# Last layer of a four-layer kernel: gate transposes ahead of the shared products, square root ahead of the weight rounding

## The edit

In the head of the stage ScalarE now takes a square root of a constant into a scratch column first, then the square root of the variances, and only then rounds the weights (`w_hi`) and copies the spread matrix. In the tail TensorE transposes the gates of blocks 0 and 1 first, and the two sets of shared products, the four first spreads and the last two transposes follow in a new order. VectorE makes `gate_lo` of blocks 2 and 3 after the first block's multiplications instead of ahead of them.

```diff
             @block.vector (tail)
-                for q in range(NB):
+                def split_gate(q):
                     dve.wait_ge(s["gate_hi_ready"], q + 1)
                     nc.vector.tensor_tensor(gate_lo[:, q, :], ps_t[0:E, :] if q % 2 == 0 else ps_r[0:E, :],
                                             gate_hi[:, q, :], ALU.subtract).then_inc(s["gate_lo_ready"], 1)
+                split_gate(0)
+                split_gate(1)
                 for b in range(NB + 1):
+                    if b == 1:
+                        split_gate(2)
+                        split_gate(3)
             @block.scalar
+                nc.scalar.activation(warm[:], c("ones")[:, 0:1], ACT.Sqrt)
+                stats_on_scalar(act)
                 act.wait_ge(weights_loaded, 16)
                 nc.scalar.copy(split.w_hi[:], weights[:, 0:2 * NF * P]).then_inc(s["w_hi_ready"], 1)
                 nc.scalar.copy(spread[:], c("spread")[0:E, :]).then_inc(s["spread_ready"], 1)
-                stats_on_scalar(act)
             @block.tensor
-                shared(0)
-                shared(1)
-                pe.wait_ge(s["gate_ready"], 1)
-                for q in range(NB):
+                def turn_gate(q):
                     if q >= 2:
                         pe.wait_ge(s["gate_lo_ready"], q - 1)
                     for k in range(4):
                         dst = ps_t if q % 2 == 0 else ps_r
                         mm = nc.tensor.transpose(dst[0:E, P * k:P * k + P], gate[:, 4 * q + k, :], ident)
                     mm.then_inc(s["gateT_ps_ready"], 1)
-                pe.wait_ge(s["spread_ready"], 1)
-                pe.wait_ge(s["act_ready"], NB * NF)
...
-                for f in range(NR):
-                    spread_gate(0, f)
+                pe.wait_ge(s["gate_ready"], 1)
+                turn_gate(0)
+                turn_gate(1)
+                shared(0)
+                pe.wait_ge(s["spread_ready"], 1)
+                pe.wait_ge(s["act_ready"], NB * NF)
+                spread_gate(0, 0)
+                spread_gate(0, 1)
+                shared(1)
+                spread_gate(0, 2)
+                spread_gate(0, 3)
+                turn_gate(2)
+                turn_gate(3)
                 for b in range(NB):
                     down(b)
```

More of the change, by code:

```diff
@@ L1433, in grouped_experts @@
         spread = sb(f"{tag}_spread", [E, NR * P], F32R)
+        warm = sb(f"{tag}_warm", [P, 1])
         gate_hi = sb(f"{tag}_gate_hi", [E, NB, 512], F32R)
```

## What the kernel has to compute

```python
x = x + _L3_ffn_ref(_layernorm(x), ...)        # the last line of the whole computation

def _L3_ffn_ref(x, router_w, correction_bias, gate_w, up_w, down_w, shared_gate_w, shared_up_w, shared_down_w):
    xf = x.reshape(S, C)
    sg = xf @ shared_gate_w.T
    su = xf @ shared_up_w.T
    shared_out = jax.nn.silu(sg) * su @ shared_down_w.T
    topk_idx, w, _scores = _route(xf, router_w, correction_bias)
    combine = jnp.zeros((S, E), xf.dtype).at[jnp.arange(S)[:, None], topk_idx].add(w)
    g = jnp.einsum('sc,ech->esh', xf, gate_w)
    u = jnp.einsum('sc,ech->esh', xf, up_w)
    h = jax.nn.silu(g) * u
    hw = h * combine.T[:, :, None]
    routed = jnp.einsum('esh,ehc->sc', hw, down_w)
    return (shared_out + routed).reshape(B, T, C)
```

## Where the time went without the edit

| | before |
|---|---|
| median of 3 runs | 1000.53 us (999.32 to 1006.48) |
| the profiled execution | 1005.23 us, span 1003.4 us |
| mean granted TensorE clock over the span | 0.825 |
| PE / DVE / ACT / POOL busy over the span | 81% / 54% / 41% / 36% |

### One profiled run, no edit

How to read it: one execution, slowest core, us unless ns; L and a number is a source line. 1 busy time by engine, 2 the same in 40 slices (tenths; PEclk the granted TensorE clock), 3 DMA queues, 4 the chain that set the end, 5 groups by cost and what they waited for, 6 DMA issues and landing times. The chain is left out here.

```text
span 1003.4 us, 19667 instructions
## 1 busy us (share of the span) xinstructions
PE 813.4 (81%) x7280; PEld 663.8 (66%) x7280; DVE 545.8 (54%) x1461; ACT 407.6 (41%) x893; POOL 356.9 (36%) x402
## 2 busy tenths in 40 slices
PE   3899666985995508999767989389999979959998
PEld 1678464754774407999556856378888847748666
DVE  4478442236794643444381166675555548967732
ACT  0466421223565304444376675432222246644300
POOL 4696252675433671554201054520000057421000
PEclk9799757986897557999766975599999988978958
DMA  8920133120001112220340132000000000000000
GB/s 339 388 93 2 35 104 109 33 67 2 2 3 42 56 45 64 59 56 30 105 174 4 54 95 57 1 1 1 1 0 0 0 2 2 3 1 1 1 10 32
DMA packets 34728, 52.05 MB, mean 52 GB/s; under 512 B 5688, under 2 KB 25807, under 8 KB 33618
## 3 DMA queue, kind: packets, MB, share of 16 engines
q1 hardware_dynamic: 29378, 41.34, 12.1%
q0 software_dynamic: 4608, 8.23, 2.7%
q10 hardware_dynamic: 656, 1.32, 0.3%
HBM read 34.36 MB, written 16.44 MB: 51 GB/s over the span
## 5 line engine op out<-in xcount | busy, mean ns | idle before, releaser
L748 POOL DMA_INDIRECT l_tokens<-y_rows,where x64 | 63.6, 993 | 92.3 <-DVE y_rows L918 60.7
L1354 ACT ACTIVATE l2f_sg<-l2f_ps_g 128x512 f32<-128x512 f32 x64 | 38.2, 599 | 102.6 <-PE l2f_ps_g L171 102.6
L1408 PEld LDWEIGHTS l2f_ps_y<-late_w,l2f_h 128*128 128x128 f32 x512 | 61.9, 191 | 2.4
L1408 PE MATMUL l2f_ps_y<-late_w,l2f_h 128*128 128x128 f32 x512 | 62.1, 275 | 0.0
L1305 DVE SCALAR_TENSOR_TENSOR x<-l2f_ps_y,l2f_gate,x 128x128 f32 (+1 forms) x128 | 37.0, 346 | 36.4 <-PE l2f_ps_y L1408 36.4
L387 POOL MEMSET l3a_vb<- 128x1152 f32 x4 | 4.5, 1172 | 145.7 <-POOLq L99 145.7
L1293 DVE TENSOR_TENSOR l2f_h<-l2f_sg,l2f_ps_u 128x512 f32<-128x512 f32 x64 | 43.6, 686 | 21.7 <-PE l2f_ps_u L171 17.7
L2113 PE MATMUL l2a_ps_k<-l2a_qz,pe_rows 128*64 128x64 f32 x512 | 39.3, 335 | 13.3 <-ACT l2a_khop L2024 8.8
L2295 POOL DMA_INDIRECT pe_rows<-in_rpe,hops x32 | 31.4, 981 | 46.1 <-issue 26.8
L906 DVE TENSOR_TENSOR l1f_work<-l1f_sg,l1f_ps_u 128x384 f32<-128x384 f32 (+1 forms) x64 | 30.5, 485 | 31.6 <-ACT l1f_sg L994 24.2
L2113 PEld LDWEIGHTS l2a_ps_k<-l2a_qz,pe_rows 128*64 128x64 f32 x512 | 36.8, 175 | 14.7 <-issue 14.4
(11 more groups left out here) (488 smaller groups left out, 2347.2 us busy)
## 6 DMA issues: line engine op xcount, KB each, us to landing
l_weights<-in_L_experts SPq DMA_DIRECT2D x1, 6144.0 KB, 30.7
l_weights<-in_L_experts SPq DMA_DIRECT2D x1, 4096.0 KB, 12.9
late_w<-in_L_experts SPq DMA_DIRECT2D x1, 3072.0 KB, 10.4
l_slots_in<-pe_rows SPq DMA_DIRECT2D x1, 2580.0 KB, 39.2
l1f_rows<-l_slots_in SPq DMA_DIRECT2D x16, 129.0 KB, 2.2
l_tokens<-pe_rows SPq DMA_DIRECT2D x1, 2048.0 KB, 43.5
l2a_khop<-l_tokens SPq DMA_DIRECT2D x8, 256.0 KB, 4.5
l2a_work<-max_scratch SPq DMA_DIRECT2D x16, 128.0 KB, 3.1
```

What stands on the lines that cost most here:

```text
L748: nc.gpsimd.indirect_dma_start(out=tokens, out_offset=bass.IndirectOffsetOnAxis(ap=where[0:n, ch % 8, a:a + 1], axis=0), in_=y[0:n, ch % 2 ...
L1354: nc.scalar.activation(sg[:, f % 2, :], ps_g[:, f % 2, :], ACT.Silu).then_inc(s["act_ready"], 1)
L1408: mm = nc.tensor.matmul(ps_y[:, e % 2, r], h[:, e % 2, f, r], w_down(e, f), start=f == 0, stop=f == NF - 1)
```

## Expected

The prediction took both ends of the last mixture to lie on the chain that sets the end, with TensorE's clock the largest term: 1.8 + 3.4 + 12.2 is 17.4 us, giving 984.5 us, range 980 to 996.

## Timing with the edit

The edit saved 1.3% of the run time.

| | before | after |
|---|---|---|
| median | 1003.04 us (999.32 to 1006.48, 4 runs) | 990.32 us (987.47 to 1000.0, 4 runs) |
| profiled execution, its span | 1005.23 us, 1003.4 us | 990.14 us, 988.3 us |
| mean granted clock, profiled execution | 0.825 | 0.837 |

The ratio is 0.9872, with a 95% interval of 0.9833 to 0.9911: faster by about 1.3%. The time lies in the predicted range of 980 to 996 us and 5.8 us above the likeliest value of 984.5 us.

What follows compares the result with a forecast made beforehand.

Steps and rivals of the forecast that it cites:

- The clock comes back, worth about 12.2 us: Tail, routed products: denser work ahead keeps TensorE from falling to 0.50, saving 10.7 us in eight rounds and 1.5 us behind.
- the two rows compared: Tail profile: 40 matmuls in 12.6 us at 0.50 against 32 in 5.8 us at full clock, 0.315 against 0.181 us each.
- The routed products start about 3.4 us sooner: Tail, ahead of routed products: transposes first and shared products as filling cover ScalarE's and VectorE's splitting, some 3.4 us.
- The earlier square root gives 1.8 us: Head: the table load runs while VectorE gathers statistics, so the first normalisation starts near 893.8 instead of 895.64 us.
- its case for a slower kernel: Head and tail: clock still drops, sooner, and GpSimd's weight rounding slows VectorE's normalisation; about 1003 us, slower given 0.02.
- The clock holds or does not: Tail: denser work keeps TensorE's clock, called likely, 12.2 us; with the clock merely unchanged the time is 995 us.
- the timed runs were up to 5 us shorter than the profiled one: Whole kernel: a caution that earlier timed runs, up to 5 us shorter than the profiled one, may suffer less low clock.

## Afterwards

### Why the prediction was right, and where its terms were off

The main cause of the gain is TensorE's clock in the last stretch. From the first routed product to the last addition the same 184 products took 42.27 us before, at a mean granted clock of 0.65, and 29.21 us after, at 1.00: 13.06 of the 15.1 us between the two profiled executions. 0.50 and 1.00 are the levels of 1.2 and 2.4 GHz. Before, TensorE had been busy for 4.45 of the 7.11 us ahead of the routed products, with transposes and narrow spreads. The clock fell within them, at about 956.5 us, and stayed low until about 987.2 us although TensorE was busy for 25.37 of the first 26.15 us of routed products. After, TensorE was busy all the time ahead of them. The new order of the tail alone took 987.9 us against 1004.34 us and had the whole gain; the new head alone, with the old tail, took 1006.07 us, and its trace shows the low clock again (42.93 us from the first routed product to the end).

That the full clock does not need the new order was shown by a kernel with the old order and 12 useless products in its waits: in its traced execution it took 11.09 us ahead of the routed products, a little more than the 10.73 us of before, and 29.05 us from there to the end. Its four executions took 986.12 to 1002.48 us, so it is not shown that the clock holds in all of them. Why the clock stays in one execution and falls in another behind the same dense work is open.

Point by point:

- *The clock comes back, worth about 12.2 us* (10.7 us in the first eight rounds of routed products, 1.5 us behind them). Right: 13.06 us, though the rounds gave 11.30 us of it (26.15 us against 14.85) and what follows 1.76 us (16.12 against 14.36). The rounds were priced a little low because the two rows compared were not of quite the same mixture: the one at full clock had 8 spreads, the longer instructions, to 24 products, the one at half clock 8 to 32.
- *The routed products start about 3.4 us sooner.* Right in kind, a little large: the stretch went from 10.73 to 7.90 us, 2.83 us. The sum had put transposes and spreads at 3.7 us beside 3.57 us of shared products; TensorE was in fact busy for 8.07 of the 10.73 us, so that only 2.66 us were waits. Transposes, shared products and spreads fill the 7.90 us completely, so that nothing more was to be had.
- *The earlier square root gives 1.8 us.* This step failed. The head took 16.81 us instead of 16.50 us, and the new head alone left the time where it was (ratio 1.0009, 0.9981 to 1.0036). The normalisations did start 1.86 us sooner, counted from the first statistics, but GpSimd's subtraction of 3.43 us, which makes the low parts of the weights, now started in their midst, and one normalisation took 3605 ns instead of some 339 ns. Two more took 1357 and 1368 ns beside GpSimd's subtractions for the tokens. Together the sixteen took 9.51 us instead of 6.08 us. Before, the weights' subtraction had nearly ended when they began and stretched the first of them to 1208 ns; a second took 1364 ns beside a subtraction for the tokens. With the weights' subtraction held back until all sixteen were done, which put off the others as well, none took over 349 ns and the head took 13.89 us, 2.61 us less than before. The prediction named this contention only as a part of its case for a slower kernel and gave it no price in the sum. In the trace before, the two normalisations of 1208 and 1364 ns among fourteen of about 339 ns were the sign.
- *The clock holds or does not.* Too simple. With the same tail and a shorter head (the weights' subtraction held back) the clock fell in the profiled execution some 8 us into the routed products, at the border of blocks 0 and 1, where TensorE waits 0.78 us, and these and the rest took 36.94 us. That may be a reason for the spread of the times after the change, 987.47 to 1000.0 us: the slowest of them has a mean granted clock of 0.829 against 0.837 to 0.840 of the other three. No trace of that execution was taken, so this is argued and not shown, and the mean clock over a whole span is weak evidence, since it takes in the layers ahead. With the subtraction held back the traced execution, in which the clock did fall, was the longest of its four (989.43 us) and had the highest mean (0.846), and with the waits filled one of 996.29 us had 0.844 where one of 986.12 us had 0.842.

The profiled executions differ by 15.1 us, 2.3 us less than the forecast 17.4 us: the head is 2.1 us of that, the shorter order 0.6 us and the later start of the stage 0.5 us, against 0.9 us more from the clock. The likeliest value was 984.5 us and the median 990.32 us. Of these 5.8 us, 2.3 us are the terms just named. Another 2.4 us come mostly from the profiled execution of before, which was longer than its median (1005.23 against 1003.04 us): the medians differ by only 12.7 us where the profiled executions differ by 15.1 us. The last 1.1 us are the base: 984.5 and 17.4 us add up to a base of about 1002 us, and the median of before came out at 1003.04 us. The prediction had warned that the timed runs were up to 5 us shorter than the profiled one (5.9 us by its table) but took nothing off for it. That the median fell inside the range owes something to luck: one of the four executions, at 1000.0 us, lies outside it, and the clock's part is not the same in every execution.

On the shared path of VectorE and GpSimd the Trainium skill's page "SBUF — State Buffer", in "SBUF: two separate sides", says of GpSimd and a VectorE instruction in a two-port mode, or with two inputs in SBUF, that whichever starts first holds the shared pair for the whole instruction and that "the other fully blocks". The trace agrees that one waits for the whole of the other: 3605 ns of one normalisation beside a 3.43 us subtraction. It does not show the mode, nor who started first: by the records the normalisation began at 895.31 us, 0.09 us ahead of the subtraction, and was the one delayed. The Trainium skill's page "TensorE: Matmul & The Clock Gate", in "Part 1: The HAM clock gate", says that idleness lowers the clock and sustained activity raises it. The thin stretch, with TensorE idle for 2.66 of its 7.11 us, agrees with the first in kind; the falls behind 6.87 of 7.65 us and 6.99 of 7.01 us of busy time, with 0.78 us of waiting at the border, hardly do. The 26.15 us at 0.50 with TensorE busy for 25.37 us do not agree with the second. There the measurement decides.

### What to carry to other kernels

Where TensorE runs a long train of products at 0.50 of its clock, look at what stands ahead of it: here, moving work that had to be done anyway into the waits there brought back 13 us of clock, while the waits themselves were worth under 3 us. Price the two terms apart, and leave room for a clock that does not hold in every execution. When work on VectorE is moved earlier, look at what GpSimd does at that time: an instruction that is far longer than its siblings, beside one on GpSimd, is the sign to test for one engine blocking the other, and holding back the GpSimd instruction that is not urgent was worth 2.9 us in the head here (16.81 against 13.89 us).

### What was not expected of the hardware

- A busy TensorE does not by itself bring the clock back. Routed products of 128 columns alternating with spreads from 16 rows left it at 0.50 through 26.15 us with 25.37 us busy, while in the kernel after the same mixture ran at 1.00 from the first routed product on (14.85 us, 14.07 us busy).
- The clock can fall behind dense work. With the shared products gathered ahead of the spreads TensorE was busy for 7.88 of 8.28 us and then for 6.87 of 7.65 us, all at 1.00, and the next 12.68 us ran at 0.50. The tail of the kernel after did the same in one traced execution (36.94 us to the end) and not in two others (29.21 and 29.20 us).
- GpSimd's subtraction for the weights took 3.42 to 3.44 us with or without VectorE's normalisations beside it; all of the delay fell on VectorE.
